# Queries, output norm and weight scaling moved between engines and phases in a gated delta-rule block

### What is the reference?

```python
qkvz = (x @ W_qkvz).reshape(b_, s_, NK, 2 * DK + 2 * R * DV)
...
conv = jax.nn.silu(conv).transpose(0, 2, 1)      # 4 taps, causal
...
q = inv_scale ** 2 * _rms_norm(q)
k = inv_scale * _rms_norm(k)
beta = jax.nn.sigmoid(b_gate)
g = -jnp.exp(A_log) * jax.nn.softplus(a_gate + dt_bias)

def step(Sst, inp):
    q_t, k_t, v_t, g_t, beta_t = inp
    Sst = Sst * jnp.exp(g_t)[..., None, None]
    kv = jnp.einsum('bhk,bhkv->bhv', k_t, Sst)
    delta = (v_t - kv) * beta_t[..., None]
    Sst = Sst + k_t[..., None] * delta[:, :, None, :]
    o = jnp.einsum('bhk,bhkv->bhv', q_t, Sst)
    return (Sst, o)
...
xn = _rms_norm(out) * norm_w
gated = jax.nn.silu(z) * xn
return gated.reshape(b_, s_, VALUE_DIM) @ W_out
```

### What was edited?

`qg` and `dcy` get two buffers each, and GpSimd makes those of unit j + 1 in the chunk phase of unit j, behind the masks of `e2` and before those of `nl`. The output norm comes first in GpSimd's list of a unit. The raw weights of the next head are scaled by VectorE, in the level steps 9, 9, 10 and 11 of the third unit of a head (in the norm phase for the first head), and GpSimd only splits them.

```diff
--- before.py
+++ after.py
@@ -1231,13 +1231,11 @@
                         nc.gpsimd.tensor_tensor(ba_lo[:], w_ba[:], ba_hi[:], ALU.subtract).then_inc(split, 1)
                 pool.wait_ge(consts_in, 48)
                 nc.gpsimd.tensor_copy(sums_r[:], later[:])
-                pool.wait_ge(head_scaled, 1)
                 for i in range(3):
                     at = slice(i * PART, (i + 1) * PART)
-                    nc.gpsimd.tensor_scalar(raw_w[:, i], raw_w[:, i], tab[:, 0, i:i + 1], None, ALU.mult).then_inc(w_split, 1)
-                    pool.wait_ge(w_split, 2 * i + 1)
+                    pool.wait_ge(head_scaled, i + 1)
                     nc.gpsimd.tensor_copy(w_hi[:, :, at], raw_w[:, i]).then_inc(w_split, 1)
-                    pool.wait_ge(w_split, 2 * i + 2)
+                    pool.wait_ge(w_split, i + 1)
                     nc.gpsimd.tensor_tensor(w_lo[:, :, at], raw_w[:, i], w_hi[:, :, at], ALU.subtract)
                 pool.wait_ge(taps_in, 48)
                 for i in range(2):
@@ -1298,7 +1296,10 @@
                         dve.wait_ge(head_back, 16)
                         dve.wait_ge(factors_set, 2)
                         power_of_two(nc.vector, chain, mp, spread, exponent, 4)
-                        head_scales(nc.vector, chain, tab[:, 0, :], mp, rcp, factors).then_inc(head_scaled, 1)
+                        chain(head_scales(nc.vector, chain, tab[:, 0, :], mp, rcp, factors))
+                        for part in range(3):
+                            nc.vector.tensor_scalar(raw_w[:, part], raw_w[:, part], tab[:, 0, part:part + 1], None, ALU.mult).then_inc(head_scaled, 1)
+                        nc.vector.tensor_scalar(raw_o[:], raw_o[:], tab[:, 0, 3:4], None, ALU.mult)
 
                 dve.wait_ge(soft_done, 1)
                 chain(nc.vector.scalar_tensor_tensor(flat(expo), flat(araw), 0.0, flat(expo), ALU.max, ALU.add))
@@ -1445,7 +1446,7 @@
         gt_hi = sb("gt_hi", [P, R, S], F16)
         gt_lo = sb("gt_lo", [P, R, S], F16)
         kg = sb("kg", [P, R, S - P])
-        qg = sb("qg", [P, R, S - P])
+        qg = sb("qg", [P, 2, R, S - P])
         gates = [sb(f"gates{i}", [P, GATES, NCH, R]) for i in range(2)]
 
         cv_k = sb("cv_k", [P, S])
@@ -1463,7 +1464,7 @@
         e2 = sb("e2", [P, R, S])
 
         gb = sb("gb", [P, R, S])
-        dcy = sb("dcy", [P, R, CH])
+        dcy = sb("dcy", [P, 2, R, CH])
         nl = sb("nl", [P, R, S])
         nlhi = sb("nlhi", [P, R, S], F16)
         nllo = sb("nllo", [P, R, S], F16)
...
@@ -1912,7 +1913,7 @@
                             own["s_v"].up(last)
                             wait(pe, "p_qg", R * j + R)
                             for h in range(R):
-                                mm(ch(psO[h], c), ch(qg[:, h], c - 1), state[:, h, :], True, False)
+                                mm(ch(psO[h], c), ch(qg[:, par, h], c - 1), state[:, h, :], True, False)
                     for task in gap[3 * c]:
                         task()
                     if has_delta:
@@ -2219,6 +2220,13 @@
                     power_of_two(V, chain, mp, spread, exponent, 4)
                     own["d_tab"].up(head_scales(V, chain, tab[:, new % 2, :], mp, rcp, factors))
 
+                def scale_weights(part):
+
+                    new = j // B + 1
+                    wait(dve, "d_tab", new + 1)
+                    raw = raw_o[:] if part == 3 else raw_w[:, part]
+                    own["d_scaled"].up(V.tensor_scalar(raw, raw, tab[:, new % 2, part:part + 1], None, ALU.mult))
+
                 steps = {s: [] for s in range(STEPS)}
                 if has_prep and has_delta:
                     steps[2].append(lambda: conv(K_U, (3,)))
@@ -2246,6 +2254,8 @@
                             steps[s].append(lambda i=i: largest(i))
                     if j % B == 2:
                         steps[4].append(next_scales)
+                        for part, s in enumerate((9, 9, 10, 11)):
+                            steps[s].append(lambda part=part: scale_weights(part))
 
                 for s in range(R, STEPS):
                     if has_delta:
@@ -2275,7 +2285,7 @@
                             if c == 0:
                                 ins = V.tensor_copy(state[:, h, :], ch(psU, h))
                             else:
-                                ins = V.scalar_tensor_tensor(state[:, h, :], state[:, h, :], dcy[:, h, c:c + 1], ch(psU, h), ALU.mult, ALU.add)
+                                ins = V.scalar_tensor_tensor(state[:, h, :], state[:, h, :], dcy[:, j % 2, h, c:c + 1], ch(psU, h), ALU.mult, ALU.add)
                             own["d_s"].up(ins)
                         wait(dve, "d_s", own["d_s"].n)
                     if has_prep:
@@ -2317,7 +2327,7 @@
             def split_part(kh, part, hbs=range(HB)):
 
                 wait(pool, ("l_kq", "l_v", "l_z")[part], 16 * (kh + 1))
-                wait(pool, "d_tab", kh + 1)
+                wait(pool, "d_scaled", 4 * kh + 2 + part)
                 if part < 2:
                     wait(pool, "l_taps", 48 * (kh + 1))
                     wait(pool, "s_proj", 4 * (kh * B - 2) + 2 + 2 * part)
@@ -2328,7 +2338,6 @@
                 at = slice(part * PART, (part + 1) * PART)
                 part_rows = slice(hbs[0], hbs[-1] + 1)
                 raw = raw_w[:, part, part_rows]
-                chain(G.tensor_scalar(raw, raw, tab[:, kh % 2, part:part + 1], None, ALU.mult))
                 chain(G.tensor_copy(w_hi[:, part_rows, at], raw))
                 ins = G.tensor_tensor(w_lo[:, part_rows, at], raw, w_hi[:, part_rows, at], ALU.subtract)
                 if hbs[-1] == HB - 1:
@@ -2338,7 +2347,8 @@
 
                 wait(pool, "l_wo", 16 * (kh + 1))
                 wait(pool, "s_w", WPROD * kh * B)
-                chain(G.tensor_scalar(raw_o[:, h], raw_o[:, h], tab[:, kh % 2, 3:4], None, ALU.mult))
+                if kh > 0:
+                    wait(pool, "d_scaled", 4 * kh + 5)
                 chain(G.tensor_copy(wo_hi[:, h], raw_o[:, h]))
                 own["p_wo"].up(G.tensor_tensor(wo_lo[:, h], raw_o[:, h], wo_hi[:, h], ALU.subtract))
 
@@ -2370,13 +2380,7 @@
 
                 if has_delta:
                     wait(pool, "s_o", j)
-                    wait(pool, "l_gb", 16 * (j + 1))
                     wait(pool, "a_knT", j)
-                    wait(pool, "p_silu", 3 * j - 1)
-                    wait(pool, "d_s", R * (CH - 1) * j)
-                    own["p_dcy"].up(G.tensor_copy(dcy[:], gb[:].rearrange("p h (c t) -> p h c t", c=CH)[:, :, :, P - 1]))
-                    for h in range(R):
-                        own["p_qg"].up(G.tensor_tensor(qg[:, h, :], cv_q[:, P:S], gb[:, h, P:S], ALU.mult))
                     if behind:
                         out_scale(j - 1)
                         for h in range(R):
@@ -2423,6 +2427,12 @@
                     for h in range(R):
                         wait(pool, "a_ex", R * j + h + 1)
                         own["p_ex"].up(G.affine_select(e2[:, h, :], e2[:, h, :], [[0, CH], [1, P]], ALU.is_ge, 0.0, base=0, channel_multiplier=-1))
+                    wait(pool, "l_gb", 16 * (j + 2))
+                    wait(pool, "p_silu", 3 * j + 2)
+                    wait(pool, "d_s", R * (CH - 1) * j)
+                    own["p_dcy"].up(G.tensor_copy(dcy[:, nxt], gb[:].rearrange("p h (c t) -> p h c t", c=CH)[:, :, :, P - 1]))
+                    for h in range(R):
+                        own["p_qg"].up(G.tensor_tensor(qg[:, nxt, h, :], cv_q[:, P:S], gb[:, h, P:S], ALU.mult))
                     for g in range(R):
                         wait(pool, "d_nl", R * (j + 1) + g + 1)
                         own["p_diag"].up(G.affine_select(nl[:, g, :], nl[:, g, :], [[0, CH], [1, P]], ALU.not_equal, -1.0, base=0, channel_multiplier=-1))
```

More of the change, by code:

```diff
@@ L1502, in attn_phase @@
                  "a_tap", "a_th", "a_thz", "a_ssk", "a_sq", "a_kn", "a_knT", "a_ex", "a_hi", "a_half", "a_t", "a_t1", "a_v", "a_d", "a_sqo", "a_gt",
-                 "d_conv", "d_silu", "d_z", "d_nl", "d_aqk", "d_p", "d_e", "d_s", "d_gate", "d_lo", "d_y", "d_max", "d_tab", "d_link",
+                 "d_conv", "d_silu", "d_z", "d_nl", "d_aqk", "d_p", "d_e", "d_s", "d_gate", "d_lo", "d_y", "d_max", "d_tab", "d_scaled", "d_link",
                  "p_w", "p_wo", "p_z", "p_gt", "p_silu", "p_gm", "p_ex", "p_diag", "p_t0", "p_lo", "p_dcy", "p_kg", "p_qg", "p_ks", "p_rk", "p_fr", "p_link"]
@@ L1508, in attn_phase @@
         AHEAD = {"s_proj": 4, "s_qtr": 1, "s_ktr": 2, "s_dg": R, "a_tap": 4, "a_th": 4, "a_ssk": 1, "a_sq": 1, "a_kn": 1, "a_knT": 1, "a_ex": R,
-                 "d_conv": 4, "d_silu": 1, "p_silu": 3, "p_gm": R, "p_ex": R, "l_x": -32, "l_kq": -16, "l_v": -16, "l_z": -16, "l_wo": -16, "l_most": -16, "d_tab": -1, "l_taps": -48, "p_w": -2, "p_z": -1, "p_rk": 1}
```

(1 more changed line is left out.)

### What does the profiler show before the change?

The page is one execution under the profiler, slowest core; times in us unless marked ns, Lnnn a source line. Parts: engine busy times, 40 slices in busy tenths (PEclk is TensorE's granted clock), DMA queues, the critical chain, the costliest instruction groups (busy, mean ns, idle before and its releaser), DMA issues. The chain is left out here.

```text
span 3830.2 us, 77392 instructions
## 1 busy us (share of the span) xinstructions
PE 3439.7 (90%) x29092; PEld 2486.0 (65%) x29092; DVE 2221.2 (58%) x4262; ACT 2088.0 (55%) x5699; POOL 2409.0 (63%) x2777
## 2 busy tenths in 40 slices
PE   5996699999999999999999999999999999997898
PEld 4884366666666666666666666666666666664687
DVE  4654565656565656565656565656565656553464
ACT  3433456555555555555555555555555555563343
POOL 2102667676768676867676868686868686873110
PEclk8998899999999999999999999999999999998899
DMA  4325111212121212121212121212121212111421
GB/s 157 116 46 83 49 54 58 81 56 80 57 80 59 81 53 75 58 80 56 81 55 78 57 81 56 82 58 81 55 82 60 80 53 82 56 62 45 171 56 34
DMA packets 211427, 272.37 MB, mean 71 GB/s; under 512 B 88945, under 2 KB 119793, under 8 KB 209905
## 3 DMA queue, kind: packets, MB, share of 16 engines
q1 hardware_dynamic: 201792, 251.50, 20.7%
q0 software_dynamic: 4464, 14.36, 1.0%
q10 hardware_dynamic: 4800, 1.56, 0.3%
HBM read 178.02 MB, written 89.16 MB: 70 GB/s over the span
## 5 line engine op out<-in xcount | busy, mean ns | idle before, releaser
L2047 ACT ACTIVATE at_t<-at_inv 128x512 f16<-128x512 f32 x768 | 460.4, 600 | 489.9 <-PE at_inv L1855 489.6
L2258 DVE TENSOR_TENSOR at_pml<-at_prod,at_cst 128x256 f16<-128x256 f32 x768 | 323.0, 421 | 269.5 <-PE at_prod L1629 263.4
L1629 PE MATMUL at_proj<-x_hi,at_w_hi 128*128 128x512 f16 x1024 | 389.4, 380 | 10.6 <-PEq L1170 10.6
L2410 POOL TENSOR_TENSOR at_gm<-at_cst,at_gates 128x512 fp32r<-128x512 f32 x256 | 261.5, 1042 | 216.3 <-PE at_misc L1629 216.3
L1629 PE MATMUL at_proj<-x_lo,at_w_hi 128*128 128x512 f16 x1024 | 390.0, 381 | 0.0
L1629 PE MATMUL at_proj<-x_hi,at_w_lo 128*128 128x512 f16 x1024 | 389.1, 380 | 0.0
L1853 PE MATMUL at_inv<-at_pml,at_t 128*128 128x64 f16 x3072 | 300.1, 198 | 57.5 <-DVE at_pml L2258 48.0
L1853 PEld LDWEIGHTS at_inv<-at_pml,at_t 128*128 128x128 f16 x3072 | 238.6, 101 | 167.7 <-DVE at_pml L2258 127.9
L1629 PE MATMUL at_prod<-at_t,at_nlhi 128*128 128x64 f16 (+1 forms) x3584 | 295.0, 200 | 24.0 <-DVE at_cv_z L2298 15.5
L2157 DVE SCALAR_TENSOR_TENSOR at_cv_v<-at_proj,at_cw,at_cv_v 128x511 f32<-128x511 f32 (+2 forms) x384 | 287.5, 749 | 21.8 <-ACT at_cv_v L1971 8.3
L1855 PE MATMUL at_inv<-at_t,at_pml 128*128 128x64 f16 x3072 | 296.8, 197 | 0.0
(11 more groups left out here) (322 smaller groups left out, 10338.1 us busy)
## 6 DMA issues: line engine op xcount, KB each, us to landing
rows<-x SPq DMA_DIRECT2D x64, 1024.0 KB, 5.5
x<-rows SPq DMA_DIRECT2D x64, 1024.0 KB, 4.3
at_gb<-decays SPq DMA_DIRECT2D x64, 512.0 KB, 3.7
at_raw_w<-w_qkvz SPq DMA_DIRECT2D x48, 512.0 KB, 7.7
ffn_weights<-ffn_w SPq DMA_DIRECT2D x1, 11776.0 KB, 36.9
ffn_w<-ffn_weights POOLq DMA_DIRECT2D x4, 2688.0 KB, 24.0
at_raw_o<-w_out SPq DMA_DIRECT2D x16, 512.0 KB, 3.6
f_xnext<-x_in SPq DMA_DIRECT2D x4, 1024.0 KB, 5.2
```

The source lines that it names most:

```text
L1629: return nc.tensor.matmul(out, lhsT, rhs, start=start, stop=stop)
L2047: own["a_t"].up(A(grown(t16[:, s % R].rearrange("p a t -> p (a t)"), s // R), grown(psT[s % R], s // R), ACT.Copy))
L2258: own["d_p"].up(V.tensor_tensor(pml[:, level - 1, g].rearrange("p (c b a m) -> p c b a m", c=CH, a=2, m=m)[:, :, :, 0, :], psP[:, 0:S // 2 ...
L2410: last = G.tensor_tensor(gm[:, k], incl.unsqueeze(1).to_broadcast([P, CH, P]), new_gates[:, g, at:at + CH, h:h + 1].to_broadcast([P, CH, P ...
```

### How fast was the old version?

| | |
|---|---|
| time, median of 3 (lowest to highest) | 3832.82 us (3830.5 to 3836.89) |
| the profiled execution | 3831.92 us, span 3830.2 us |
| mean granted clock of TensorE | 0.963 |
| TensorE busy (PE) | 3439.7 us, 90% |
| weight loads (PEld) | 2486.0 us, 65% |
| GpSimd (POOL) | 2409.0 us, 63% |
| VectorE (DVE) | 2221.2 us, 58% |
| ScalarE (ACT) | 2088.0 us, 55% |

### What happened to the run time?

The edit saved 2.4% of the run time.

The changed kernel takes 3739.59 us (median of 4 runs, 3737.42 to 3741.12) against 3831.66 us before (median of 4). The ratio is 0.9755, with a 95% interval of 0.9739 to 0.977: faster by about 92 us, at the far side of the forecast of 3758 us and inside its range.

A forecast was written before the change was run, and what follows sets the result against it. TensorE sets the attention phase's time, so its idle waits count. Norm -85, keys -15, VectorE's passes +20 and delayed masks +5 sum to -75 us, giving 3758 us, range 3722 to 3802 us.

The forecast's parts named there:

- The wait for the norm: TensorE's gated-output transpose waiting for GpSimd's output norm: about 105 us over 63 unit boundaries, 85 taken as saved, squares bounding next.
- The two causes of the late norm: At unit boundaries, GpSimd's weight scaling (2.85 us per part) and grown queries (1.96 us); removing both starts the norm 2.5 us earlier.
- The scaled keys: TensorE's key wait behind GpSimd's weight split, 1.66 us in one unit of four: 27 us, of which 15 counted as saved.
- VectorE's passes: Four scaling passes per head in the level steps, up to 4.8 us, mostly in idle time: 1.3 us stall each head, 20 us.
- The queries ahead of the diagonal masks: Queries moved into GpSimd's earlier chunk phase may delay the next unit's inverse: 5 us charged; worst case 1.96 us per unit.

### Why was the prediction right, and which steps missed?

**The main cause.** In three of four units TensorE stood idle in the level steps for 1.8 to 2.6 us until GpSimd's output norm was through, since GpSimd was behind when the input of the norm was ready. That wait fell from 111.0 to 26.3 us. With GpSimd's norm made late again in the changed kernel, by two repeated pairs of passes ahead of it and nothing else changed, the wait rose to 133.7 us and the kernel from 3739.6 to 3871.9 us.

**The wait for the norm, right in size.** The forecast worked out 105 us and took 85 us of it as saved; it was 84.7 us of 111.0. The new bound is the forecast one: GpSimd idles 2.50 us until ScalarE's last square and starts about 0.2 us behind it, in every unit. The 20 us held back had a reason, the squares as the next bound, but no working, so the near hit on 85 is in part luck.

**The two causes of the late norm, wrong in part.** The forecast read one boundary, into the second unit of a head, where the norm began 2.53 us late, and named two causes: the queries ahead of the norm, and the scaling. It then took the norm to come about 2.5 us earlier at all 63 boundaries. The start of the norm after ScalarE's last square, by the unit in which it falls (us, median over the heads):

| kernel | second | third | fourth | first |
|---|---|---|---|---|
| before | 2.52 | 0.08 | 1.99 | 1.73 |
| changed | 0.23 | 0.23 | 0.23 | 0.23 |
| queries and order changed, GpSimd still scales | 1.05 | 0.24 | 0.54 | 0.27 |
| scaling on VectorE, queries ahead of the norm as before | 0.08 | 0.08 | 0.08 | 0.08 |
| changed, with the norm made late again | 1.95 | 1.96 | 1.95 | 1.95 |

TensorE's wait for the norm in the kernel before follows the first row: 2.6, 0.2, 2.1 and 1.8 us. The third unit has no weight split ahead of its norm, and there the norm was on time behind the queries. So the queries are no cause by themselves; they run while ScalarE squares, unless GpSimd is behind. What puts it behind is the split with its scaling: two passes of 1.57 us over the output weights ahead of the second unit (the 2.85 us that the forecast names is the pass of the other weights, ahead of the fourth and the first).

**Two halves that do not add.** With the queries and the order alone the kernel took 3736.9 us, with the scaling on VectorE alone 3734.3 us, with both 3739.6 us. The lateness was about 2.5 us at its largest; the queries with the copy of the decays are 2.15 us of GpSimd's time ahead of the norm and the scaling 2.85 or 3.1 us, so either is most or all of it, and the wait for the norm fell by 66 us with the first alone and by 93 us with the second alone, of 111. That the three times come out alike is also a balance: with the order alone 18.5 us more of this wait and 21 us more of that for the scaled keys stay than with both, while VectorE's passes, which cost 41 us, are not there. With these passes cut to one column and the rest of the change in place the kernel took 3699.0 us, 38 us less than with the order alone.

**The scaled keys, right and undersized.** 15 us were taken of about 27; the wait fell from 26.3 to 2.2 us. With GpSimd still scaling it stayed at 23.3 us, and with the scaling on VectorE alone it was 2.1 us, so it is the shorter split that clears it.

**VectorE's passes, mis-sized by half.** 20 us were charged. The wait for the masked products rose by 42.3 us, and with the passes cut to one column the kernel took 3699.0 us, 40.6 us less. The length of the passes was not what missed: the forecast had up to 4.8 us per head, at 1.21 us per pass from VectorE's reduction over the same tile, and they took 77.9 us in 15 heads, 5.2 us per head. What missed is the overlap: the forecast took most of them to fit in VectorE's idle time and charged 1.3 us of stall per head, and it was 2.8 us. The passes and their neighbours in the changed kernel (instructions of one line: shortest, median, longest in ns; then the timeline of VectorE and, in the third fence, of GpSimd):

```profile
L2228 DVE TENSOR_SCALAR at_raw_w<-at_raw_w,at_tab x45: 745/1407/1749, 558.4 to 3174.9; 128x1024 f32<-128x1024 f32 x45
L2228 DVE TENSOR_SCALAR at_raw_o<-at_raw_o,at_tab x15: 762/769/1620, 562.7 to 3177.2; 128x1024 f32<-128x1024 f32 x15
```

```profile
1489.17 3.04 DVE L2228 TENSOR_SCALAR at_raw_w<-at_raw_w,at_tab 128x1024 f32<-128x1024 f32 x2
1492.13 0.41 DVE L2268 TENSOR_TENSOR at_pml<-at_prod,at_cst 128x256 f16<-128x256 f32 x1
...
1494.80 1.62 DVE L2228 TENSOR_SCALAR at_raw_o<-at_raw_o,at_tab 128x1024 f32<-128x1024 f32 x1
```

```profile
1489.94 1.72 POOL L2378 TENSOR_TENSOR at_th<-at_th,at_cv_q 128x512 f32<-128x512 f32 x1
1491.73 1.60 POOL L2379 TENSOR_TENSOR at_cv_q<-at_cv_q,at_th 128x512 f32<-128x512 f32 x1
...
1494.71 1.15 POOL L2342 TENSOR_TENSOR at_w_lo<-at_raw_w,at_w_hi 128x512 f16<-128x512 f32 x1
```

TensorE waited 1.82 us for the masked product behind the pair, 0.72 us behind the third pass and 1.16 us behind the one for the output weights. That last tile is not smaller, as the forecast had it, but 128x1024 as well. The same pass takes 0.75 us at its shortest and 1.75 us at its longest, and beside GpSimd both engines slow down. The pass over the output weights took 1.62 us in the seven heads in which GpSimd's subtraction `at_w_lo` had begun 0.09 us before it, as here, and 0.77 us in the other eight. GpSimd's SiLU passes over the queries, 1.72 and 1.60 us here, average 1.38 and 1.35 us over all units and 1.27 us with VectorE's passes cut to one column. The Trainium skill, "SBUF — State Buffer", section "SBUF: two separate sides", says that VectorE, in a two-port mode or with two SBUF inputs, and GpSimd share one port pair under an exclusive lock, held for a whole instruction, in which the later one blocks. The trace agrees in that both sides grow, 0.77 to 1.62 us and 1.27 to 1.72 us. How much of the 42 us is this slowing and how much the bare length of the passes stays open: no run moved the passes away from GpSimd's work or to other steps.

**The queries ahead of the diagonal masks, charged at 5 us and not seen.** A wait of TensorE for these masks that the kernels without the move don't have is 0.8 us, once. Without that move the kernel took 3734.3 us against 3739.6 us, but the runs overlap, so no more is shown than that the move gains nothing beside the scaling.

**The clock, left out.** The sum had no term for it. TensorE's busy time for the same 29092 matmuls fell by 31.9 us, and the stretches at 1.2 GHz between 500 and 3300 us went from 37 (126.3 us in all) to 12 (41.0 us). A unit with such a stretch has 1.2 us more busy time than one without, which gives 30 us for the 25 that are gone. With the norm late again they were 41, and busy time was 3455.3 us. That is why the measured 92 us exceed the forecast of 75: 32 us of clock, 9 us more at the keys, 9 us at the start of the first projection (found in each of the runs with the scaling on VectorE) and 5 us not lost at the masks, against 22 us more for VectorE's passes, 8 us in the norm phase, where its scaling now stands ahead of the decays, and 5 us in the other waits. These add up to 20 us, which with the forecast's 75 is the 94.5 us by which the span of the profiled execution fell; the median time fell by 92.1 us.

### What carries over to other kernels?

Look at every kind of unit before a cause is named: of two works ahead of a late step, the one that also stands ahead of a punctual one is no cause by itself. Where an engine is late by a fixed amount, count what it needs to lose before it meets the next bound, and price two relief measures together and not as a sum: here about 2.5 us had to go, and each half of the change took about that. When work goes from GpSimd to VectorE, the idle time to ask for is that of the steps it is put in, and not of the engine as a whole: VectorE was busy for 58% of the span, and still more than half of the 5.2 us per head came out as TensorE's stall. A stall of TensorE costs more than its wait when the granted clock falls behind it, so a sum of waits alone is too small in both directions.

### What did the runs show of the hardware?

- One VectorE scaling pass of 128x1024 float32 took between 0.745 and 1.749 us in the same kernel, with a median of 1.407 us and all beside GpSimd's work; the pass over the output weights, of the same shape, took about 0.77 us in eight heads and 1.62 us in the seven in which a GpSimd subtraction of 128x512 had just begun. GpSimd's own scaling of that shape took 2.85 us.
- GpSimd's SiLU passes of 128x512 took 1.27 us, and 1.60 to 1.72 us beside VectorE's passes.
- GpSimd's grown queries took 1.00 us for each head at the unit boundary and 1.25 us on average in the chunk phase (mean of 128 passes, 128x384).
- Stretches at 1.2 GHz come and go with the stalls for the norm (37 before, 12 after, 41 with the norm late again), but not one for one: the kernel before has one in a third unit with only 0.2 us of that stall, beside 2.6 us for VectorE and 1.5 us for the keys. A third unit of the changed kernel with 5.1 us of stalls for VectorE ran at a granted clock of 1.00 in 50.1 us, another with 6.3 us at 0.97 in 52.5 us. What picks the unit stays open.
